# The output stage moved into the block of the attention

## What was changed

The output stage's programs become part of the attention's block, after each engine's last round. Its buffers (o_n, the inverses, o_hi, o_lo, and the hi and lo of Wo, in pieces of two chunks) are laid over parts of the attention's and projection's buffers. In the last round ACT and DVE also split the first four groups of Wo (units 9, 10, 12 and 14) and units 0 and 1 of o (units 11 and 13), each by DVE one unit later than by ACT; POOL scales these two after its last split of keys. Their loads, and the store of the first half of the inverses, are issued by the sync engine in the same round. The remaining groups of Wo follow the last round: eight groups, unit 2 of o, four groups, unit 3, and so on. Cut to its core (`stage_output` is removed; its bodies are the new ones but for the order):

```diff
@@ -614,8 +614,8 @@
     eng.dma_start(tile[:], inp["wo_t"][s * w:(s + 1) * w].rearrange("(c p) o -> p c o", p=P)).then_inc(sem, 16)
-def stage_project_attend(nc, inp, ident, xT_hi, xT_lo, tabs, wn0, w_in0, table, len_i, q0, kT0, vc0, first, size,
-                         wo, wo_in, q_d, k_d, v_d, o_d, inv_d):
+def stage_project_attend_output(nc, inp, ident, xT_hi, xT_lo, tabs, wn0, w_in0, table, len_i, q0, kT0, vc0, first, size, at_room_b,
+                         wo, wo_in, room_a, room_b, q_d, k_d, v_d, o_d, inv_d, x3_d, out_d):
...
+        CH = HQ * D // P
+        Q = 4
+        CQ = CH // Q
+        O_UNROLL = 2 * Q
+        CS = CH // SL
+        WG = 2
+        GROUPS, FIRST_GROUPS = CH // WG, CQ // WG
...
+        o_n = [by_batch(room_a[:, i * O_PART // 4:(i + 1) * O_PART // 4]) for i in range(2)]
+        inv_rows = [by_batch(room_a[:, (2 + i) * O_PART // 4:(3 + i) * O_PART // 4]) for i in range(2)]
+        x3 = [q0[:].rearrange("p h q -> p (h q)")[:, i * H:(i + 1) * H] for i in range(2)]
+        y = [room_b[:, i * H:(i + 1) * H] for i in range(2)]
+        after_work = Region(nc, "out", at_work, WORK)
+        o_hi = [after_work.sb(f"o_hi{i}", [P, CQ, P], F32R) for i in range(2)]
...
+        wo_hi = [pieces[2 * g].sb(f"wo_hi{g}", [P, WG, H], F32R) for g in range(GROUPS)]
+        wo_lo = [pieces[2 * g + 1].sb(f"wo_lo{g}", [P, WG, H], F32R) for g in range(GROUPS)]
...
+        SPLIT_O = {11: 0, 13: 1}
+        SPLIT_W = {9: 0, 10: 1, 12: 2, 14: 3}
...
+                def next_wo(s):
+                    sp.wait_ge(w_hi, (s - 1) * CS // WG)
+                    sp.wait_ge(w_lo, (s - 1) * CS // WG)
+                    load_wo(sp, inp, s, wo[s % 2], wo_in[s % 2])
                 for i in range(2):
                     load_wo(sp, inp, i, wo[i], wo_in[i])
-                batches(B // 2 - 1, True)
-                for half in range(2):
-                    sp.wait_ge(inv_kept, half + 1)
-                    sp.dma_start(inv_d[half * P:(half + 1) * P, :], invT[:, half, :]).then_inc(inv_stored, 16)
-                sp.wait_ge(inv_stored, 32)
+                for slot in range(2):
+                    sp.wait_ge(o_stored[slot], B // 2 * 16)
+                sp.wait_ge(q_split, (B - 1) * HK)
+                sp.wait_ge(k_split, (B - 1) * HK)
+                load_x3(0, 0)
+                load_o(0, 0)
+                load_o(0, 1)
+                store_inv(0)
+                load_inv(0, 0)
+                load_inv(0, 1)
+                store_o(B - 2)
+                next_wo(2)
+                for i in range(2, Q):
+                    sp.wait_ge(o_lo_done, i - 1)
+                    load_o_and_inv(0, i)
+                next_wo(3)
+                store_o(B - 1)
+                store_inv(1)
                 for slot in range(2):
                     sp.wait_ge(o_stored[slot], (B // 2 + 1) * 16)
-                    sp.wait_ge(wo_in[slot], 16)
+                for i in range(4, SL):
+                    next_wo(i)
+                def store_y(t, s):
+                    sp.wait_ge(summed, t + 1)
+                    sp.dma_start(out_d[bass.ds(t, 1)].rearrange("a p h -> (a p) h"), y[s]).then_inc(y_stored[s], 16)
+                def output(it, i, first, tail):
+                    u = it * O_UNROLL + i
+                    if not (tail and i + 2 >= O_UNROLL):
+                        sp.wait_ge(o_lo_done, u + 1)
+                        if (i + 2) % Q == 0 and not (first and i + 2 == Q):
+                            sp.wait_ge(summed, it * 2 + (i + 2) // Q - 1)
+                        load_o_and_inv(it, i + 2)
...
+                    pool.wait_ge(o_in[s], (it * (O_UNROLL // 2) + i // 2 + 1) * 16)
+                    pool.wait_ge(inv_in[s], (it * (O_UNROLL // 2) + i // 2 + 1) * 16)
+                    g.tensor_tensor(o_n[s], o_n[s], inv_rows[s], ALU.mult).then_inc(o_scaled, 1)
...
+                def output(it, i, tail):
+                    u, q = it * O_UNROLL + i, i % Q
+                    pe.wait_ge(o_lo_done, u + 1)
+                    if isinstance(it, int) and i < Q:
+                        pe.wait_ge(w_lo, (q + 1) * CQ // WG)
+                    if q == 0 and not (isinstance(it, int) and it == 0):
+                        pe.wait_ge(summed, it * 2 + i // Q - 1)
+                    for c in range(CQ):
+                        w = q * CQ + c
+                        last = three_pass(pe, py[i // Q], o_hi[i % 2][:, c, :], o_lo[i % 2][:, c, :], wo_hi[w // WG][:, w % WG, :],
+                                          wo_lo[w // WG][:, w % WG, :], w == 0, w == CH - 1)
+                    last.then_inc(unit_done, 1)
...
+                def split_w_lo(c):
+                    s = c * WG // CS
+                    dve.wait_ge(w_hi, c + 1)
+                    v.tensor_tensor(wo_lo[c][:], wo[s % 2][:, c * WG % CS:c * WG % CS + WG, :], f32(wo_hi[c][:]), ALU.subtract).then_inc(w_lo, 1)
...
+                    if tail and j - 1 in SPLIT_W:
+                        split_w_lo(SPLIT_W[j - 1])
+                    if tail and j - 1 in SPLIT_O:
+                        output(0, SPLIT_O[j - 1], True)
...
+                for c in range(FIRST_GROUPS, 3 * FIRST_GROUPS):
+                    split_w_lo(c)
+                output(0, 2, True)
+                for c in range(3 * FIRST_GROUPS, GROUPS):
+                    split_w_lo(c)
+                for i in range(3, O_UNROLL):
+                    output(0, i, True)
...
+                def split_w(c):
+                    s = c * WG // CS
+                    act.wait_ge(wo_in[s % 2], 16 * (s // 2 + 1))
+                    act.activation(wo_hi[c][:], wo[s % 2][:, c * WG % CS:c * WG % CS + WG, :], ACT.Copy).then_inc(w_hi, 1)
+                def output(it, i):
+                    u = it * O_UNROLL + i
+                    act.wait_ge(o_scaled, u + 1)
+                    if not isinstance(u, int) or u >= 2:
+                        act.wait_ge(unit_done, u - 1)
+                    src = o_n[i % 2].rearrange("p b (c t) -> p c b t", c=CQ)
+                    dst = o_hi[i % 2][:].rearrange("p c (b t) -> p c b t", b=BT)
+                    act.activation(dst, src, ACT.Copy).then_inc(o_hi_done, 1)
...
+                    if tail and j in SPLIT_W:
+                        if j == 10:
+                            act.wait_ge(k_split, B * HK)
+                        split_w(SPLIT_W[j])
+                    if tail and j in SPLIT_O:
+                        output(0, SPLIT_O[j])
...
```

More of the change, by code:

```diff
@@ L688, in stage_project_attend @@
         invT = after_x.sb("invT", [P, 2, P])
+        CH = HQ * D // P
[5 more added lines that the diff above has]
+        GROUPS, FIRST_GROUPS = CH // WG, CQ // WG
+        PIECE = 4 * WG * H
+        O_PART = 4 * BT * CQ * S
+        inv_of = inv_d.rearrange("(b h) q -> b (h q)", b=B)
+        by_batch = lambda x: x.rearrange("p (b x) -> p b x", b=BT)
+        o_n = [by_batch(room_a[:, i * O_PART // 4:(i + 1) * O_PART // 4]) for i in range(2)]
[4 more added lines that the diff above has]
+        o_hi = [after_work.sb(f"o_hi{i}", [P, CQ, P], F32R) for i in range(2)]
+        o_lo = [after_work.sb(f"o_lo{i}", [P, CQ, P], F32R) for i in range(2)]
+        after_prob = after_x.at - 4 * (2 * P + B * HK) - 2 * 4 * GROUP * KEYS
+        pieces = [after_x.at, after_x.at + PIECE]
+        pieces += [at_free + i * PIECE for i in range(4)]
+        pieces += [after_work.at, after_work.at + PIECE]
+        pieces += [after_prob + i * PIECE for i in range(4)]
+        pieces += [at_w0 + i * PIECE for i in range(WT // PIECE)]
+        pieces += [at_wn1 + i * PIECE for i in range(WT // 2 // PIECE)]
+        pieces += [at_free + 4 * (PG * HK * PS + HK * QS) + i * PIECE for i in range(2)]
+        pieces += [at_room_b + (1 + i) * PIECE for i in range(3)]
+        pieces += [at_w1 + i * PIECE for i in range(WT // PIECE)]
+        pieces = [Region(nc, "out", a, PIECE) for a in pieces[:2 * GROUPS]]
+        wo_hi = [pieces[2 * g].sb(f"wo_hi{g}", [P, WG, H], F32R) for g in range(GROUPS)]
+        wo_lo = [pieces[2 * g + 1].sb(f"wo_lo{g}", [P, WG, H], F32R) for g in range(GROUPS)]
         pair = [m.psum(f"pair{i}", [P, 2 * BANK]) for i in range(3)]
@@ L693, in stage_project_attend @@
         pt = [m.psum(f"pt{i}", [P, BANK]) for i in range(2)]
+        py = [pair[i][:, 0:BANK] for i in range(2)]
         po = [pair[2][:, i * BANK:(i + 1) * BANK] for i in range(2)]
@@ L743, in stage_project_attend @@
         o_stored = [m.sem(f"o_stored{i}") for i in range(2)]
+        w_hi = m.sem("w_hi")
+        w_lo = m.sem("w_lo")
+        o_in = [m.sem(f"o_in{i}") for i in range(2)]
+        inv_in = [m.sem(f"inv_in{i}") for i in range(2)]
+        o_scaled = m.sem("o_scaled")
+        x3_in = [m.sem(f"x3_in{i}") for i in range(2)]
+        o_hi_done = m.sem("o_hi_done")
+        o_lo_done = m.sem("o_lo_done")
+        unit_done = m.sem("unit_done")
+        summed = m.sem("summed")
+        y_stored = [m.sem(f"y_stored{i}") for i in range(2)]
```

(164 more changed lines are left out.)

## The computation

```python
x = x + L0(x)                     # weights picked by a condition
x = x + L1(x)                     # W, and a low-rank part of 5
x = x + L2(x)                     # one of 8 weights for each batch
# L3
q, k, v = x @ Wq.T, x @ Wk.T, x @ Wv.T        # then rmsnorm and rope on q and k
scores = einsum('bqhd,bkhd->bhqk', q, k_all) * SCALE
scores = where(valid, scores, -1e30)
probs = softmax(scores)
o = einsum('bhqk,bkhd->bqhd', probs, v_all).reshape(32, 32, 4096)
x = x + einsum('bse,de->bsd', o, Wo)
```

## The kernel as it stood

| what | value |
| --- | --- |
| median of 3 runs | 1267.31 us (1263.7 to 1267.56) |
| profiled execution, its own time | 1260.25 us |
| span of its profile | 1258.4 us |
| PE busy over the span | 1183.2 us, 94% |
| DVE, ACT, POOL busy | 827.0 (66%), 680.0 (54%), 723.2 us (57%) |
| PE busy, 1000 to 1020 us (attention) | 20.00 of 20 us, clock 1.00, DMA 0.97 |
| PE busy, 1030 to 1040 us (attention's last units) | 10.00 of 10 us, clock 1.00, DMA 0.00 |
| PE busy, 1040 to 1060 us (between the stages) | 3.51 of 20 us, clock 0.67, DMA 0.66 |
| PE busy, 1070 to 1080 and 1080 to 1090 us | 3.49 and 0.78 of 10 us, clock 0.87 and 0.50 |
| PE busy, 1100 to 1120 us (output stage) | 20.00 of 20 us, clock 1.00 |

### Profiler output for the unedited kernel

One profiled execution on the slowest core, in us unless ns is written; L12 is line 12 of the kernel. 1 busy time (PEld: TensorE's weight loads), 2 busy tenths in 40 slices (PEclk: granted clock), 3 DMA queues, 4 the chain that ended last, 5 costly groups with the idle time before them and its releaser, 6 DMA issues. The chain is left out here.

```text
span 1258.4 us, 28182 instructions
## 1 busy us (share of the span) xinstructions
PE 1183.2 (94%) x8010; PEld 1041.0 (83%) x8010; DVE 827.0 (66%) x1748; ACT 680.0 (54%) x1581; POOL 723.2 (57%) x567
## 2 busy tenths in 40 slices
PE   7987999999999899999999999999999994499998
PEld 5624788888888799999899899999999993388887
DVE  7575677777876777777677777787777764322221
ACT  4164344444443577777677777777777764221221
POOL 1201899999999855555555555555555541244443
PEclk9998999999999999999999999999999997799999
DMA  9265644434444689999999999999999966677773
GB/s 341 104 211 190 198 128 137 111 102 137 129 109 129 175 251 275 297 286 283 292 273 285 302 296 297 293 287 286 288 288 284 295 198 230 209 214 222 201 224 122
DMA packets 253872, 282.60 MB, mean 225 GB/s; under 512 B 56037, under 2 KB 208613, under 8 KB 253830
## 3 DMA queue, kind: packets, MB, share of 16 engines
q1 hardware_dynamic: 244758, 257.44, 68.5%
q10 hardware_dynamic: 9072, 24.65, 6.6%
HBM read 235.74 MB, written 46.27 MB: 224 GB/s over the span
## 5 line engine op out<-in xcount | busy, mean ns | idle before, releaser
L1082 DVE CUSTOM_DVE_ANT_1 att_neg<-att_mask,pa_pair 128x576 f32<-128x576 f32 x256 | 192.9, 754 | 120.2 <-PE pa_pair L109 116.8
L1262 ACT ACTIVATE att_prob<-att_neg,att_nmax 128x544 f32<-128x544 f32 x256 | 191.5, 748 | 114.4 <-DVE att_nmax L1082 107.4
L923 POOL TENSOR_TENSOR att_k_lo<-att_kT,att_k_hi 128x544 fp32r<-128x544 f32 x128 | 173.2, 1353 | 127.7 <-ACT att_k_hi L1285 127.7
L923 POOL TENSOR_TENSOR att_k_lo<-all_room_a,att_k_hi 128x544 fp32r<-128x544 f32 x124 | 167.7, 1354 | 128.9 <-ACT att_k_hi L1285 128.7
L1134 DVE COPY att_pT<-pa_pt 128x512 f32<-128x512 f32 x256 | 176.0, 687 | 34.8 <-PE pa_pt L953 34.8
L107 PE MATMUL pa_pair<-prj_wt_hi,early_xT_lo 128*128 128x512 f32 (+1 forms) x512 | 180.4, 352 | 6.5 <-DVE prj_wt_lo L1144 6.5
L108 PE MATMUL pa_pair<-prj_wt_lo,early_xT_hi 128*128 128x512 f32 (+1 forms) x512 | 174.7, 341 | 0.0
L109 PE MATMUL pa_pair<-prj_wt_hi,early_xT_hi 128*128 128x512 f32 (+1 forms) x512 | 173.2, 338 | 0.0
L107 PE MATMUL pa_pair<-att_k_hi,att_q_lo 128*128 128x288 f32 (+1 forms) x512 | 169.0, 330 | 1.0 <-POOL att_k_lo L923 1.0
L1497 POOL TENSOR_TENSOR out_o_n<-out_o_n,all_room_b 128x1024 f32<-128x1024 f32 x32 | 77.3, 2415 | 139.2 <-DMA all_room_b<-inv_scratch 139.2
L953 PE MATMUL pa_pt<-all_ident,att_prob 128*128 128x128 f32 x1024 | 154.5, 274 | 1.5 <-ACT att_prob L1262 1.5
(11 more groups left out here) (146 smaller groups left out, 2695.2 us busy)
## 6 DMA issues: line engine op xcount, KB each, us to landing
all_room_a<-in_k_cache_t SPq DMA_DIRECT2D x256, 128.0 KB, 3.1
att_kT<-in_k_cache_t SPq DMA_DIRECT2D x256, 128.0 KB, 3.2
all_room_b<-in_L_cond_v_cache SPq DMA_DIRECT2D x166, 128.0 KB, 3.5
att_vc<-in_L_cond_v_cache SPq DMA_DIRECT2D x160, 128.0 KB, 3.5
q_scratch<-prj_qst SPq DMA_DIRECT2D x64, 256.0 KB
o_scratch<-att_ost SPq DMA_DIRECT2D x32, 512.0 KB, 5.5
out_o_n<-o_scratch SPq DMA_DIRECT2D x32, 512.0 KB, 3.6
all_room_b<-inv_scratch SPq DMA_DIRECT2D x32, 512.0 KB, 5.5
```

Of the source, the lines that this page charges most:

```text
L923: g.tensor_tensor(k_lo[j % SPLITS][:], kT[j // HK % 2][:, :, j % HK, :], f32(k_hi[j % SPLITS][:]), ALU.subtract).then_inc(k_split, 1)
L1082: v.tensor_tensor_reduce(halves[0], halves[1], ps[j % 2][:, :, 0:KA], 1.0, 3.0e38, ALU.add, ALU.min, nmax[j % 2][:]).then_inc(maxed, 1)
L1262: act.activation(prob[j // GROUP % 2][:, j % GROUP, :], neg[j % 2][:, 0:KEYS], ACT.Exp, bias=nmax[j % 2][:, 0:1], scale=-1.0, accum_out=to ...
```

## Measured

Over 20 runs of each, the kernel before took 1265.32 us (median) and the changed kernel 1256.78 us. Single executions of the changed kernel spread from 1244 to 1272 us; the profiled one took 1246.46 us, the second shortest of the 20. The span of the changed kernel's trace is 14.0 us shorter than that of before (1258.4 us), so this pair of traces shows more than the medians do.

A forecast was written before the change was run, and what follows sets the result against it. PE bounds the attention and most of the output stage, so only the join can win, at most some 36 us. Unit 3 starting near 1074 instead of 1097 gives 23 us, less 2: 21 us, 1246 us, 8 in 10 between 1237 and 1256.

The forecast's parts named there:

- the attention's end: End of the attention's last round: forecast at 1046 us, 3 us later than before; units 0 and 1 then run at once.
- the slices of Wo: Join: slices 4 and 5 issued about 1050 us, landed by 1060, unit 2 at 1064; slices 6 and 7 landed by 1070.
- the start of unit 3: Output stage: unit 3 forecast to start near 1074 us instead of about 1097, which gives 23 us.
- The receipts of the last stores: Join, after the attention: slice 4 of Wo is issued only after the last stores, 4 us later, at about 1050 us.
- The attention's delay: Attention's last round: inserted ACT and DVE work and competing loads make it end 3 us later, at 1046 us.
- the forecast's term for the inserted work and the competing loads: Attention's last round: inserted ACT and DVE work, and loads competing with the last pages of values, cost 3 us.
- The steady part: Output stage after unit 3: PE may wait once for unit 5's o, so 2 us are taken off the gain.
- The rival of the forecast: Output stage: without their lead, loads of o stretch a slot's cycle from 10.9 to 12.6 us; 1270 us; slower has chance 0.03.

## Looking back

### Why the prediction was wrong

The change makes the kernel faster, by 8.5 us in the medians (ratio 0.993, 0.9902 to 0.9958), where 21 us were forecast. The forecast added up the attention's end, then the slices of Wo, then the start of unit 3 of the output stage, from which PE works on. The step that failed is the one of the slices.

**The main cause: Wo's slices come one after the other through two buffers, and slice 3 was left out of the sum.** The forecast let units 0 and 1 run at once after the attention, and let slices 4 and 5 be requested together at about 1050 us, as soon as the last stores were done, and land by 1060. But unit 1 needs slice 3, which no term of the sum held. It is requested only when group 3 of Wo is split, at the attention's very end: at 1049.49 us, landing 9.23 us later. Slice 5 takes the same buffer and is requested only at 1062.26 us, then slice 7: 6.21 and 4.99 us to land, each followed by 3.4 us of splits. Unit 1 started at 1062.34 us, unit 2 at 1073.14 (forecast 1064), unit 3 at 1081.67 (forecast 1074). The 7.7 us by which unit 3 came late cover the 7 us between the 21 us forecast and the 14.0 us by which this pair of traces differs. Without the loads of slices 4 to 7 (a kernel that computes with the wrong rows of Wo) the time was 1247.57 us, 9.2 us less than the changed kernel, and units 1, 2 and 3 ran without a stop between them. A part of this is clock: in the changed kernel unit 2 followed a stop of 3.7 us and its first matmuls started 0.43 us apart, so it took 8.4 us, against 5.45 without the late slices. Slice 3 was still loaded in that kernel; its share, a stop of 6.5 us before unit 1, is read from the trace and was not tried alone.

**The receipts of the last stores** were a term of the forecast (4 us before slice 4). They do hold slice 4 back: with these receipts awaited only after the slices' requests it was requested 5.9 us earlier. But slice 5 decides, and that kernel took 1256.92 us, against 1256.78 without the edit.

**The attention's delay** was taken as 3 us. It was 7.2 us. About 3.7 us of it were left when the first half of the inverses was stored ahead of the slices; that is near the forecast's term for the inserted work and the competing loads. The rest is a wait that the forecast missed: the receipt of that 64 KB store took 9.38 us behind 3 MB of loads (4.9 us when it was stored ahead), and ACT, whose instructions stand in order, held up the attention's probabilities for 3.75 us while it waited for the scaled o. The Trainium skill, "DMA: Bandwidth & Descriptors", section "Queues, rings and completion order", says that the increment of a semaphore lands only after every earlier write of that DMA engine, across its queues; the 9.38 us agree with that, though no run parts it from the store's own bytes waiting their turn. Yet with this wait gone the median fell only to 1254.06 us, a fall that the intervals don't tell from none.

**The steady part** came out at the forecast's size, but not for its reason, so this is luck. The forecast took 2 us off because PE might wait once for unit 5's o; from unit 3 to the end the changed kernel took 162.7 us against 161.1, yet PE's only wait for o there was 0.2 us, before unit 7. The rival of the forecast, that without a lead the loads of o set a slower pace (12.6 us for a slot's cycle instead of 10.9, a figure that comes from no row), didn't come true in this trace (5.43 us a unit). It did for a while in others: with the inverses stored first, unit 3 to the end took 176.2 us, with slots' cycles of 13.9 us and 7.7 us of waits; with the receipts awaited later 166.3 us, with both edits 165.5. In the medians it doesn't show: with the loads of inverses left out from unit 4 on, half of what this part loads, the two kernels were still 8.5 us apart (1256.62 and 1265.16 us).

**From 14 us in the traces to 8.5 us in the medians.** The first pair of traces was a lucky one: the changed kernel's profiled execution lay 10.3 us below its median, that of the kernel before (1260.25 us) 5.1 below its own. Counted from the end of the last looped round, the spans of this pair differ by 14.5 us, those of the pair without the loads of inverses by 10.0. The trace of the changed kernel without these loads shows where 4 us can go: the last splits of Wo meet POOL's scaling of unit 4 and take 4.51 us instead of 2.36, PE stops for 5.01 us instead of 0.1, and runs unit 3's first matmuls at the 1.2 GHz level (granted clock 0.50). The Trainium skill, "GPSIMD Engine Reference", section "Key points", says that GpSimd shares its SBUF interfaces with VectorE and contends with instructions of two SBUF inputs, which these splits are; the two durations agree with that. In three more traces, those with the inverses stored first, with the receipts awaited later and with both, the split of unit 3's o was stretched in the same way (3.3 us instead of 1.15), and PE stopped for 3.7 to 5.2 us before unit 3. So of the five traces with all slices loaded only that of the changed kernel itself escaped. How often this happens in its other executions is not shown, since each kernel has one trace, and so the last 5.5 us between 14.0 and 8.5 have no proven cause. Nor is the meeting new: in the kernel before the split of unit 2's o took 2.75 us, with POOL's scaling of unit 3 running over it.

### What to carry to other kernels

When loads pass through a ring of buffers, write down for each slice when its buffer comes free, and let the sum follow that chain (free, request, land, split) from the first slice that isn't there yet; drawing the first quarter of the work forward moves the chain's start, not its length. Before a wait is put into an engine that others depend on, look at what stands ahead of the awaited transfer: the receipt of a 64 KB store took 9.38 us behind megabytes of loads, and 4.9 us ahead of them. And compare medians with medians: a pair of traces can show 14 us where 20 runs show 8.5.

### What the runs showed of the hardware

- The store of 64 KB took 9.38 us to its receipt behind 3 MB of requested loads, and 4.9 and 5.1 us in the two kernels that requested it ahead of these; the two such stores of the kernel before, with the queues empty, took 2.1 us at the least.
- A slice of 1 MB took 4.99 us to land with little beside it, and 9.2 to 10.0 us (slice 3, six traces) when loads of o and inverses were requested just before it and the last stores just behind it.
- Two requests of o that come close together can stay together for some cycles: with the inverses stored first, units 5 and 6 were requested 1.3 us apart, their scalings on POOL then started in pairs 13.9 us apart (1086.18, 1100.13, 1113.92 and 1127.91 us) where PE needs 10.9 for two units, and PE waited 7.7 us in all after unit 3 had started, until the pairs drew apart. That trace is the slowest from unit 3 on, 176.2 us against 162.7; it doesn't show in that kernel's median.
